# Two-piece query weight load, reordered prologue and a moved result turn in a fused attention block

### What is the reference?

```python
# x (64, 64, 128), context (64, 64, 96); 16 heads of 64; all f32
x = _attn(_ln(x, g1, b1), _ln(x, g1, b1), Wq1, Wk1, Wv1, Wo1, bo1) + x
x = _attn(_ln(x, g2, b2), context, Wq2, Wk2, Wv2, Wo2, bo2) + x
x = _geglu_ff(_ln(x, g3, b3), Wp, bp, Wf, bf) + x

def _attn(xq, xc, Wq, Wk, Wv, Wo, bo):
    q = (xq @ Wq).reshape(B, N, HEADS, D_HEAD)   # k, v alike, from xc
    scores = jnp.einsum('bnhd,bshd->bhns', q, k) * D_HEAD ** (-0.5)
    attn = jax.nn.softmax(scores, axis=-1)
    out = jnp.einsum('bhns,bshd->bnhd', attn, v).reshape(B, N, HEADS * D_HEAD)
    return out @ Wo + bo
```

### Which lines change?

The query weight of the first attention is loaded in two column pieces with a semaphore each (every piece holds both column ranges that one piece of the split reads), the first ahead of layer norm 1's gain and offset; group 2's rows of x come ahead of the value weight. Group 2's statistics, scaling, gain and offset move ahead of the work on group 0's softmax sums. The split of the output weight moves from step 0 to the prologue, and so does the sum for group 0's second tile. The query products wait for the first piece of the split weight, and for the second from their third bank on. In each step before the thirtieth the turn of the result follows the key products. The filler ahead of the first turn is 16 matmuls with the identity in place of 28 transposes.

```diff
--- before.py
+++ after.py
@@ -121,6 +121,7 @@
 
 
         w_in = [[sem(f"w_in{a}{w}") for w in "qkvo"] for a in range(2)]
+        q_in = [sem(f"q_in{c}") for c in range(2)]
         w_hi = sem("w_hi")
         w_lo = sem("w_lo")
         x_in = [sem(f"x_in{i}") for i in range(4)]
@@ -269,13 +270,20 @@
                 sp.dma_start(gam[:, n, :], g.partition_broadcast(128)).then_inc(done, 16)
                 sp.dma_start(bet[:, n, :], b.partition_broadcast(128)).then_inc(done, 16)
 
+            def load_q(c):
+
+                half = slice(256 * c, 256 * c + 256)
+                sp.dma_start(raw[0][:, :].rearrange("d (r k) -> d r k", r=2)[:, :, half],
+                             Wq1.rearrange("d (r k) -> d r k", r=2)[:, :, half]).then_inc(q_in[c], 16)
+
             load_x(0)
+            load_q(0)
             load_norm(0, g1, b1, g_in)
-            load_w(0, 0, Wq1)
+            load_q(1)
             load_w(0, 1, Wk1)
             load_x(1)
+            load_x(2)
             load_w(0, 2, Wv1)
-            load_x(2)
             load_w(0, 3, Wo1)
             load_norm(1, g2, b2, c_in)
             load_norm(2, g3, b3, c_in)
@@ -409,11 +417,11 @@
             gain_offset(0, 0, True)
             inverse_std(1)
             gain_offset(1, 0)
-            fold_sums(0, 0)
             inverse_std(2)
             centre_scale(2, 0)
+            gain_offset(2, 0)
+            fold_sums(0, 0)
             normalise(0, 0)
-            gain_offset(2, 0)
             fold_sums(0, 1)
             normalise(0, 1)
             pool.wait_ge(c_in, 128)
@@ -455,8 +463,11 @@
         def _(act):
             def split_weight(a, w, pieces=(0, 1)):
 
-                act.wait_ge(w_in[a][w], 64 if w == 3 else 16)
+                if (a, w) != (0, 0):
+                    act.wait_ge(w_in[a][w], 64 if w == 3 else 16)
                 for c in pieces:
+                    if (a, w) == (0, 0):
+                        act.wait_ge(q_in[c], 16)
                     act.activation(w_piece(a, w, c, 0), raw_piece(a, w, c), ACT.Copy).then_inc(w_hi, 1)
 
             def xt_half(K, par, a):
@@ -521,8 +532,6 @@
                     v_copies(J + 1, 1 - par, (1, 2))
                     exp(J + 1, 0, 1)
                     v_copies(J + 1, 1 - par, (3,))
-                if isinstance(J, int) and J == 0:
-                    split_weight(0, 3)
                 if isinstance(J, int) and J in W2_STEPS:
                     split_weight(1, W2_STEPS.index(J))
                 if known(J) > 0:
@@ -548,6 +557,7 @@
             split_weight(0, 2)
             qk_copies(0, 1)
             xt_half(1, 1, 0)
+            split_weight(0, 3)
             v_copies(0, 0, (0,))
             exp(0, 0, 0)
             v_copies(0, 0, (1, 2))
@@ -697,9 +707,6 @@
                 if more:
                     maxes(J + 1, 0, 0, (1,))
                 norm_aggregate(J + 3)
-                if isinstance(J, int) and J == 0:
-                    sums(0, 1)
-                    split_weight(0, 3)
                 if more:
                     sums(J + 1, 0)
                 av_rest(J, 0)
@@ -725,12 +732,14 @@
             norm_first(1)
             split_weight(0, 1)
             norm_apply(1, 0)
+            norm_first(2)
             split_weight(0, 2)
             xt_rest(1, 1, 0, ps_m)
             maxes(0, 0)
-            norm_first(2)
             maxes(0, 1)
             sums(0, 0)
+            split_weight(0, 3)
+            sums(0, 1)
             dve.wait_ge(x_in[3], 16)
             steps(dve, step)
             av_rest(FFK - 1, 1)
@@ -817,13 +826,15 @@
                 if w == 0:
                     pe.wait_ge(xt_lo, K + 1)
                     if isinstance(K, int) and K in (0, A2):
-                        pe.wait_ge(w_lo, W_PLACE[a, 0] + 2)
+                        pe.wait_ge(w_lo, W_PLACE[a, 0] + (1 if K == 0 else 2))
                 else:
                     if a == 1:
                         pe.wait_ge(ct_lo, K - (A2 - 1))
                     if isinstance(K, int) and K in (0, A2):
                         pe.wait_ge(w_lo, W_PLACE[a, 1] + 2)
                 for x in range(4):
+                    if w == 0 and x == 2 and isinstance(K, int) and K == 0:
+                        pe.wait_ge(w_lo, W_PLACE[0, 0] + 2)
                     if w == 1 and x > 0:
                         pe.wait_ge(qk_out, 8 * K + x)
                     elif not first:
@@ -976,10 +987,10 @@
                     projections(J + 2, par, phase(J + 2, a), 0)
                 if known(J) == 31:
                     up_products(0, 0, range(NCH), True)
+                if known(J) < 30:
+                    projections(J + 2, par, phase(J + 2, a), 1)
                 if known(J) > 0:
                     turn_back(J - 1, ps_m)
-                if known(J) < 30:
-                    projections(J + 2, par, phase(J + 2, a), 1)
 
             def up_products(f, par, chunks=range(2 * NCH), first=False):
 
@@ -1044,10 +1055,10 @@
             def busy(n):
 
                 for _ in range(n):
-                    pe.transpose(ring[0][:, 0:128], ident[:, :], ident[:, :])
+                    pe.matmul(ring[0][:, 0:128], ident[:, :], ident[:, :], start=True, stop=True)
 
             pe.wait_ge(id_done, 2)
-            busy(28)
+            busy(16)
             turn(0, 0, 0)
             projections(0, 0, 0, 0, True)
             projections(0, 0, 0, 1, True)
```

### Where does the old version spend its time?

One profiled execution on the slowest core, in us unless ns is written; L12 is line 12 of the kernel. 1 busy time (PEld: TensorE's weight loads), 2 busy tenths in 40 slices (PEclk: granted clock), 3 DMA queues, 4 the chain that ended last, 5 costly groups with the idle time before them and its releaser, 6 DMA issues.

```text
span 709.4 us, 30013 instructions
## 1 busy us (share of the span) xinstructions
PE 678.0 (96%) x12220; PEld 627.7 (88%) x12220; DVE 405.6 (57%) x942; ACT 503.1 (71%) x996; POOL 461.2 (65%) x540
## 2 busy tenths in 40 slices
PE   7879999999999999999999999999999999699997
PEld 7769998999999998989999999999999998599996
DVE  3455655555555555666555555555555555378884
ACT  4667777777777777778777777777777777476774
POOL 3576665666666666666666666666666666858782
PEclk9999999999999999999999999999999999899999
DMA  7551111111111110011111111111111111001011
GB/s 206 140 137 32 32 31 33 30 30 30 30 30 30 30 30 21 14 37 38 38 38 37 35 36 35 35 35 35 35 35 35 30 31 33 3 1 30 22 30 38
DMA packets 25624, 28.47 MB, mean 40 GB/s; under 512 B 7520, under 2 KB 15712, under 8 KB 25568
## 3 DMA queue, kind: packets, MB, share of 16 engines
q1 hardware_dynamic: 25568, 27.67, 15.7%
HBM read 8.79 MB, written 2.10 MB: 15 GB/s over the span
## 4 chain that ended last, share of the span: by engine, by line
PE 45%; DVE 18%; ACT 13%; issue 11%; POOL 9%; DVEq 1%; DMA 1%; POOLq 0%; ACTq 0%; SPq 0%
PE ring L841 9%; POOL fold L379 8%; PE ring L925 7%; DVE mx L662 6%; PE ps_m L945 5%; ACT kT L475 5%; DVE P L666 4%; PE ring L912 4%; PE ring L859 4%; PE ring L1017 4%; DVE ol L678 4%; ACT qT L475 3%; PE ps_s L1005 3%; PE ps_s L889 3%; PE ring L1005 3%
## 5 line engine op out<-in xcount | busy, mean ns | idle before, releaser
L379 POOL TENSOR_TENSOR fold<-P 128x512 f32<-128x512 f32 x64 | 83.1, 1299 | 177.0 <-ACT P L488 177.0
L671 DVE TENSOR_REDUCE sm<-fold 128x16 f32<-128x128 f32 x64 | 18.3, 286 | 197.0 <-POOL fold L379 197.0
L389 POOL TENSOR_TENSOR P<-P,rs 128x1024 f32<-128x1024 f32 x64 | 121.9, 1905 | 2.7 <-ACT P L488 2.7
L488 ACT ACTIVATE P<-P 128x512 f32<-128x512 f32 x128 | 80.8, 632 | 58.1 <-DVE P L666 57.9
L504 ACT ACTIVATE oh<-ring 128x512 fp32r<-128x512 f32 x128 | 69.5, 595 | 72.9 <-PE ring L925 72.7
L678 DVE TENSOR_TENSOR ol<-ring,oh 128x512 fp32r<-128x512 f32 x128 | 80.5, 671 | 53.4 <-ACT oh L504 53.3
L662 DVE TENSOR_REDUCE mx<-ps_s 128x8 f32<-128x512 f32 x128 | 87.5, 684 | 8.6 <-PE ps_s L889 7.6
L666 DVE TENSOR_TENSOR P<-ps_s,mx 128x512 f32<-128x512 f32 x128 | 88.5, 692 | 6.4
L379 POOL TENSOR_TENSOR fold<-fold 128x256 f32<-128x256 f32 (+1 forms) x128 | 76.8, 600 | 10.0
L912 PE MATMUL ring<-ident,P 128*128 128x128 f32 x512 | 74.6, 279 | 7.8 <-POOL P L389 3.6
L495 ACT ACTIVATE pt<-ring 128x512 f32<-128x512 f32 x128 | 69.9, 603 | 13.8 <-PE ring L912 13.8
(11 more groups left out here) (195 smaller groups left out, 2093.8 us busy)
## 6 DMA issues: line engine op xcount, KB each, us to landing
vy<-vx SPq DMA_DIRECT2D x64, 256.0 KB, 3.7
out<-xs SPq DMA_DIRECT2D x16, 128.0 KB, 1.8
cx<-in_ctx SPq DMA_DIRECT2D x16, 96.0 KB, 3.2
raw_q<-in_L_xattn_Wq SPq DMA_DIRECT2D x2, 512.0 KB, 4.8
raw_o<-in_L_xattn_Wo SPq DMA_DIRECT2D x8, 128.0 KB, 6.1
raw_k<-in_L_xattn_Wk SPq DMA_DIRECT2D x1, 512.0 KB, 6.5
raw_v<-in_L_xattn_Wv SPq DMA_DIRECT2D x1, 512.0 KB, 7.7
wp_raw<-in_L_xattn_Wp SPq DMA_DIRECT2D x1, 512.0 KB, 9.1
```

Of the source, the lines that this page charges most:

```text
L379: pool.tensor_tensor(fold[i][:, :, :], src[:, :, 0:n], src[:, :, n:2 * n], ALU.add).then_inc(fold_done, 1)
L389: pool.tensor_tensor(v, v, rs[:, p, :].unsqueeze(2).broadcast_to([128, H, N]), ALU.mult).then_inc(p_norm, 1)
L488: act.activation(v, v, ACT.Exp, scale=SCALE).then_inc(exp_done, 1)
```

### How long did it take before?

| | us |
|---|---|
| median of 3 runs (lowest, highest) | 710.7 (710.31, 712.31) |
| the profiled execution's own time | 711.19 |
| its span | 709.4 |
| TensorE matmuls busy | 678.0 (96%) |
| ScalarE busy | 503.1 (71%) |
| GpSimd busy | 461.2 (65%) |
| VectorE busy | 405.6 (57%) |
| TensorE idle before the softmax transposes (L912), all steps | 7.8 |

### Faster or slower?

The edit saved 0.59% of the run time.

The changed kernel took 706.4 us, the median of 4 runs (706.16 to 707.37), beside 710.66 (710.31 to 712.31, 4 runs) for the kernel before: a ratio of 0.9941, interval 0.9929 to 0.9954, or 4.3 us less. Its profiled execution took 707.37 us with a span of 705.6; TensorE's matmuls were busy for 675.1 us (96%), ScalarE for 502.4, GpSimd for 461.5, VectorE for 407.9.

The account below looks back on a forecast made before the run. The prediction took TensorE to bound the kernel from 44.63 us on and a relay between engines before that. Its terms, 1.4 + 1.9 + 1.0 = 4.3 us plus 0.4 for the turn, gave 706.0 us, range 703.5 to 708.3.

Parts of the forecast that it names:

- one term: Prologue, TensorE's clock at the first query products: real matmuls as filler give 1.8 us less, 1.4 after ScalarE's copies.
- the two of the new order: Prologue: GpSimd's group 2 work moved ahead of the fold, 1.9 us; second normalisation ending earlier, about 1 us.
- The 28 transposes leave the clock low, real matmuls as filler raise it: Before the first query products: 24 products took 4.64 us against 2.83 later; higher clock gains 1.8 us, 1.4 left.
- The earlier first half of the query weight brings little: Prologue loads: the chain also needs the offsets, now queued behind 256 KB more; first product stays near 10.2 us.
- The case that I named for the other side: Clock not raised, offsets 1.2 us late, residual addition stalling TensorE 0.15 us in some 28 steps: 712; slower 0.03.
- 1.9 us from GpSimd's order, and 1.0 from the second sum: Group 2's work uses idle time before the first normalisation, 1.9 us; the next fold waits only for the exponential, about 1.
- The turn costs nothing and may bring 0.4 us: Turn behind the key products in the steps: no cost, may cover some wait for the last key copy, 0.4 us.
- What is gained by the first long run of products is kept to the end: From 44.63 us on TensorE bounds the kernel, so the prologue's 4.3 us gain at those products is kept.
- The sum of my terms, 4.7 us: Whole kernel: 1.4 clock, 1.9 GpSimd and 1.0 second normalisation, 4.3 us at the products from 44.63, plus 0.4 turn.

### Why the prediction held, and where its reasons failed

The predicted time was 706.0 us (703.5 to 708.3) and faster; 706.4 was measured. That the number came so near is in part luck: one term had the right size for a wrong reason, and the two of the new order were too large together. The gain is made in the prologue. Of the 3.8 us between the two profiled executions 3.46 are won by 41 us, 1.92 behind the first scores and 1.54 ahead of them.

The cause of the part behind the first scores is shown, and it is the new order of the work around group 0's softmax. It takes 2 us out of the stretch from the first scores to the value swap near 95 us (77.14 us before, 75.20 after); put alone into the kernel before it brought 2.2 us (709.08 against 711.29, ratio 0.9972, 0.9959 to 0.9985) and again a stretch of 75.06, and with either half of it taken back the stretch was 77.4 us or more. The part ahead of the first scores is TensorE's clock, which no longer fell in the profiled execution, so that the 24 query products took 3.11 us instead of 4.64. Here the likeliest cause is the two-piece load, which halves TensorE's idle time before the products, but this is in part argued. Put alone into the kernel before, the load brought 2.5 us (708.75 against 711.29, ratio 0.9966, 0.9955 to 0.9978), yet its profiled execution lost the clock all the same and led by only 0.54 us at the first scores. With the weight loaded whole again in the changed kernel the clock was lost, and the ratio of 0.9952 (0.9935 to 0.997) is 0.8 us above the 0.9941 of the change, which the intervals do not tell from nothing. The two parts alone add up to 4.75 us, the change brought 4.3.

- **"The 28 transposes leave the clock low, real matmuls as filler raise it": wrong.** The size fitted by luck (1.4 us expected at the first scores, 1.54 measured). In the kernel before the clock was low during most of the filler and not behind it: a transpose took 421 ns at first and 273 ns from about 7 us on. In the changed kernel the real matmuls began slow too, at 421 ns, and ended at 275. The granted clock then stood at 1.00 and fell to 0.50 at about 10.4 us, just behind the first product, after 1.94 us without work on TensorE; from the first product to the first scores it took 8.31 us instead of 6.77. With the transposes put back alone the changed kernel kept the clock in its profiled execution, the 24 query products took 3.11 us, and the time was 707.17 us (ratio 0.9946, 0.993 to 0.9963). With real matmuls and the whole load the clock was lost. So real matmuls were neither needed nor enough; a small effect of the filler's kind on how often the clock falls is not excluded. I had taken the low speed of the filler for the speed behind it; the times of the last transposes and of the turn would have told them apart. The Trainium skill ("TensorE: Matmul & The Clock Gate", Part 4) says of a transpose that "it doesn't count as PE-busy the same way". Here transposes fell from 421 to 273 ns with nothing but transposes on TensorE before them, so in this case they were enough to lift the clock.

- **"The earlier first half of the query weight brings little": wrong.** I looked only at the arrival of the offsets, which did come later than before (7.20 instead of about 6.2 us in the two first profiles). What the second split does to VectorE I left out. Before, both halves of the query weight's low part (1.29 us together) stood ahead of the low part of the turned input; in the changed kernel the first is done early (from 5.45 us, in 0.69), the second takes 0.78 us, and TensorE's idle time ahead of the first product fell from 1.94 to 0.93 us. Over the profiled executions the first product starts at 9.82 us on average with the two-piece load (six kernels, 9.25 to 10.21) and at 10.40 with the whole one (five, 10.21 to 10.68), and the clock was kept in five of six and in one of five. The mean granted clock of the whole span was 0.995, the value of an execution that loses the clock near 600 us alone, in 10 of the 35 runs with the two-piece load, in 1 of the 64 with the whole one, and in 8 of 22 where the kernel before had its idle time filled with 6 transposes or 5 matmuls. The load always came with group 2's rows of x moved ahead of the value weight, and the two were not parted. The case that I named for the other side has no term for late offsets (28 steps of 0.15 us are its 4.2 us alone); they did come 1.0 us later in the profile, and the first product stayed at 10.21 us, as I had it.

- **"1.9 us from GpSimd's order, and 1.0 from the second sum": right that the order gains, wrong in what passes on, and too large; 1.9 us together.** Counted from the first scores, the first normalisation came only 0.75 us earlier (29.53 − 18.52 against 27.24 − 16.98). Its sum was ready on GpSimd at 25.57 us, but on VectorE, which runs its program in order, it stood behind the second tile's maxima until 26.59. Even that did not reach the next group: by the same count its maxima started 0.67 us later than before (33.02 − 16.98 against 33.89 − 18.52), as the second sum, which came at 32.52 us, now stands ahead of them on VectorE. What was gained is at the fold of group 1, which had waited for the second normalisation until 40.03 us and now waits for the exponential, until 37.34. It began 1.15 us earlier by the same count and took 0.77 us less (2.65 instead of 3.42), since VectorE's split of the output weight no longer ran beside it: 1.15 + 0.77 = 1.92. I had not counted that last term at all. The halves need each other: with the output weight's split and the second sum back in step 0 the stretch was 77.38 us, no better than before, and with group 2's work put back it was 80.19, as the second sum then holds up the maxima behind it until 35.17 us and the clock falls in the wait; that kernel took 710.04 us (ratio 0.9985, 0.9965 to 1.0004).

- **"The turn costs nothing and may bring 0.4 us": no cost shows, and a gain of that size is neither shown nor excluded.** With the turn put back the time was 706.88 us (ratio 0.9938, 0.9919 to 0.9957), and the wait for the last key copy was 3.1 us in all before and 3.3 after. From the value swap near 95 us to that near 560 us the five profiled executions with the turn behind the key products took 465.6 to 466.7 us, the six with it ahead 466.2 to 468.4.

- **"What is gained by the first long run of products is kept to the end": held.** The lead was 3.46 us at 41 us, 3.64 near 560 us, 3.8 over the span. The sum of my terms, 4.7 us, was above these, by the 1.0 us that the normalisation and the fold did not bring and the 0.4 of the turn, while the first scores came 0.1 us better than I had it. That the medians differ by 4.3 us and the two profiled spans by 3.8 is within what one execution differs from another (706.16 to 707.37 us). Part of that is the fall of the clock near 600 us, with some 6.8 us at the low clock in one and 10 in the other profile: from the swap near 560 us to the end it took 146.9 us in the kernel before, 146.7 in the changed one, and 145.9 to 146.3 in eight of the other nine profiles.

What stays open is what exactly makes the clock fall. With the same TensorE program up to 14 us, 28 transposes and 0.93 us idle before the products, one profiled execution kept the clock (products from 9.25 us) and one lost it (from 9.81 us); with real matmuls as filler and 1.94 us idle it was lost in the one execution seen. The fillers were not alike either: the first faster instruction came between 4 and 6 us in the five profiles with matmuls and between 5 and 7.3 us in five with transposes, while in the sixth it came only behind them. Idle time changes how often it falls, as the counts above show, and no single length of it decides. For that reason the split of the 2.5 us of the two-piece load between the earlier start (some 0.6 us by the averages), the clock in the prologue and what its profiled execution won behind 95 us (1.6 us) is not shown.

### What carries over to other kernels?

Look at the granted clock microsecond by microsecond around the first work of TensorE before saying what set it, and hold it against the durations of equal instructions: here the column read 1.00 while the filler still ran at 421 ns a piece. A slow stretch behind a filler need not be the filler's doing; here the clock was up in between and fell again after idle time. To shorten that, follow every in-order engine that feeds the first product and ask what stands ahead of the piece that it waits for; here splitting a load let half of the unneeded work go early. And when work moves into idle time, check the other engine's queue as well, since a sum placed early can hold up the maxima behind it, and only both moves together gave the 2 us.

### What did the runs show of the hardware?

- TensorE's filler began slow in all eleven profiles (421 ns for a transpose, or for one of the two instructions that a matmul of the identity is recorded as) and ended at 272 to 275 ns in ten of them, with transposes and with matmuls. Behind it the clock could be lost at some 9 to 17 us and again at 40 to 49 us, in one profile at both places, and was lost near 600 us in all eleven. The kernel before with 5 matmuls in its first idle time won 1.3 us at the first scores and had 0.4 left near 95 us for that reason; mending one stall can leave the loss to the next.
- VectorE and GpSimd took longer side by side. The split of a 128 x 1024 weight took 1.29 us on VectorE with GpSimd idle, and 3.11 us beside GpSimd's normalisation and fold, whose first piece took 1.71 us there and 1.27 with VectorE idle (the changed kernel's at 37.34 us). The first line is the query weight's split, the second the output weight's, both of the kernel before (VectorE's timeline):

```profile
8.53 1.29 DVE L622 TENSOR_TENSOR W0ql<-raw_q,W0qh 128x512 fp32r<-128x512 f32 x2 [3.03 <-ACT W0qh L460]
...
39.18 3.11 DVE L622 TENSOR_TENSOR W0ol<-raw_o,W0oh 128x512 fp32r<-128x512 f32 x2 [1.09 <-ACT W0oh L460]
```

- The Trainium skill ("SBUF — State Buffer", Who interferes with whom) has "A DVE instruction with two SBUF inputs contends with a GpSimd instruction that reads SBUF"; these rows agree, and the changed kernel still pays some of it, with 2.93 us for the same split and 2.22 us instead of 1.91 for the normalisation beside it.
- The layer norm's offsets landed between 6.22 and 7.20 us in six profiles with the same order of these loads, so the start of the first product moves by a microsecond from one execution to the next.
